# Products of the feed-forward blocks written as two on the two 64-column tiles of the TensorE array

### Which function is being tuned?

```python
# dense block, twice (HID = 384)
m = gelu(layernorm(x) @ w1 + b1) @ w2 + b2
x = x + m

# binary block: 5 groups of 6 tiles of 128 tokens, weights are signs
y = bitlinear(x, W1, b1)          # x @ sign(W1).T + b1, divided by its largest |y| in the group, clipped
z = bitlinear(gelu(y), W2, b2)
x = x + z

# experts: 4 experts, the top 2 weighted
gate = softmax(layernorm(x) @ gate_w + gate_b)     # top 2 kept and rescaled
for e in range(4):
    x = x + gate[:, e] * (gelu(h @ w1[e] + b1[e]) @ w2[e] + b2[e])
```

### Which lines change?

Each product listed is written as two: the first with columns 0 to 63 of the stationary operand into partitions 0 to 63 of the bank, the second with columns 64 to 127 into partitions 64 to 127. Each half has the whole moving operand. The semaphore is raised by the second half. The transposes and `keep_warm` stay as they were.

```diff
--- before.py
+++ after.py
@@ -128,6 +128,14 @@
     for _ in range(times):
         pe.matmul(out.rearrange("p (a c) -> p a c", c=P), k.identb[:], k.causal[:, None, :].broadcast_to([P, n, P]),
                   start=True, stop=True, skip_group_check=True)
+
+
+def halves(pe, out, weights, moving, **flags):
+
+    for i in range(2):
+        columns = slice(64 * i, 64 * i + 64)
+        last = pe.matmul(out[columns], weights[:, columns], moving, **flags)
+    return last
 
 
 def exists(n, steps):
@@ -725,8 +733,8 @@
                     after(pe, s["x"], n)
                     for t in range(4):
                         for j in range(KH):
-                            last = pe.matmul(bank[7][:, t * C:(t + 1) * C], G[slot][:, j, t * P:(t + 1) * P], w["w2"][:, j, :],
-                                             start=(j == 0), stop=(j == KH - 1))
+                            last = halves(pe, bank[7][:, t * C:(t + 1) * C], G[slot][:, j, t * P:(t + 1) * P], w["w2"][:, j, :],
+                                          start=(j == 0), stop=(j == KH - 1))
                     last.then_inc(s["down"], 1)
 
                 def body(n, slot, first):
@@ -740,7 +748,7 @@
                     pe.wait_ge(s["hT"], n + 1)
                     after(pe, s["gelu"], KH * (n - 1))
                     for j in range(KH):
-                        pe.matmul(bank[3 * slot + j][:], w["w1"][:, j * P:(j + 1) * P], k.hT[slot][:], start=True, stop=True).then_inc(s["up"], 1)
+                        halves(pe, bank[3 * slot + j], w["w1"][:, j * P:(j + 1) * P], k.hT[slot][:], start=True, stop=True).then_inc(s["up"], 1)
                 pairs(pe, steps, body)
                 down(steps - 1, 1)
 
@@ -1353,7 +1361,7 @@
                 for i in range(2):
                     u = 2 * j + i
                     after(pe, s["h"], 6 * g + u - 3)
-                    pe.matmul(bank[2 + u % 4][:, 0:half], w1T[:, j * P:(j + 1) * P], hT[:, i * half:(i + 1) * half], start=True, stop=True).then_inc(s["up"], 1)
+                    halves(pe, bank[2 + u % 4][:, 0:half], w1T[:, j * P:(j + 1) * P], hT[:, i * half:(i + 1) * half], start=True, stop=True).then_inc(s["up"], 1)
 
         def down(g):
             pe.wait_ge(s["gelu"], KH * (g + 1))
@@ -1361,8 +1369,8 @@
             after(pe, s["ar2"], g)
             for t in range(GT):
                 for j in range(KH):
-                    last = pe.matmul(bank[6 + t // 3][:, (t % 3) * C:(t % 3 + 1) * C], H[g % 2][:, j, t * P:(t + 1) * P], w2T[:, j, :],
-                                     start=(j == 0), stop=(j == KH - 1))
+                    last = halves(pe, bank[6 + t // 3][:, (t % 3) * C:(t % 3 + 1) * C], H[g % 2][:, j, t * P:(t + 1) * P], w2T[:, j, :],
+                                  start=(j == 0), stop=(j == KH - 1))
             last.then_inc(s["down"], 1)
 
         def tokens(g):
@@ -1374,7 +1382,7 @@
 
         def spread(i, b):
 
-            return pe.matmul(bank[b][:, half:half + P], am[:, i:i + 1].broadcast_to([P, P]), k.ident[:], start=True, stop=True)
+            return halves(pe, bank[b][:, half:half + P], am[:, i:i + 1].broadcast_to([P, P]), k.ident[:], start=True, stop=True)
 
         for g in range(GROUPS):
             last = pe.transpose(bank[1][0:C, g * k.g76:(g + 1) * k.g76], k.f1[:, g, :], k.ident[0:k.g76, 0:k.g76])
@@ -1980,14 +1988,14 @@
             pe.wait_ge(s["hT"], n + 1)
             after(pe, s["gate"], GATE * (n - 1) + 1)
             for t in range(4):
-                last = pe.matmul(bank[7][:, t * EXPERTS:(t + 1) * EXPERTS], k.hT[slot][:, t * P:(t + 1) * P], k.gw[:], start=True, stop=True)
+                last = halves(pe, bank[7][:, t * EXPERTS:(t + 1) * EXPERTS], k.hT[slot][:, t * P:(t + 1) * P], k.gw[:], start=True, stop=True)
             last.then_inc(s["gl"], 1)
 
         def up(n, e, slot):
             for j in range(KH):
                 v = KH * e + j
                 after(pe, s["gelu"], UP * n + v + 1 - NB)
-                pe.matmul(bank[v % NB][:], k.ew1[:, e, j * P:(j + 1) * P], k.hT[slot][:], start=True, stop=True).then_inc(s["up"], 1)
+                halves(pe, bank[v % NB], k.ew1[:, e, j * P:(j + 1) * P], k.hT[slot][:], start=True, stop=True).then_inc(s["up"], 1)
 
         def down(n, e):
             u = EXPERTS * n + e
@@ -1995,8 +2003,8 @@
             after(pe, s["acc"], 4 * (u - 1))
             for t in range(4):
                 for j in range(KH):
-                    last = pe.matmul(bank[4 + e % 2][:, t * C:(t + 1) * C], G[e % 2][:, j, t * P:(t + 1) * P], k.ew2[:, e, j, :],
-                                     start=(j == 0), stop=(j == KH - 1))
+                    last = halves(pe, bank[4 + e % 2][:, t * C:(t + 1) * C], G[e % 2][:, j, t * P:(t + 1) * P], k.ew2[:, e, j, :],
+                                  start=(j == 0), stop=(j == KH - 1))
             last.then_inc(s["down"], 1)
 
         tokens(0, 0)
```

### What did one profiled run look like?

How to read it: one execution, slowest core, us unless ns; L and a number is a source line. 1 busy time by engine, 2 the same in 40 slices (tenths; PEclk the granted TensorE clock), 3 DMA queues, 4 the chain that set the end, 5 groups by cost and what they waited for, 6 DMA issues and landing times. The chain is left out here.

```text
span 1243.8 us, 23469 instructions
## 1 busy us (share of the span) xinstructions
PE 1126.7 (91%) x8797; PEld 774.5 (62%) x8797; DVE 703.3 (57%) x2003; ACT 525.7 (42%) x855; POOL 395.0 (32%) x616
## 2 busy tenths in 40 slices
PE   5999988899989799999999986888898887999998
PEld 2677656577656566666666664665555544677776
DVE  3899633678724466666666664573556556323232
ACT  1666532466523343333333322444344322455453
POOL 4766463665363210101011204144001001254522
PEclk9999999799979899999999997787999998999999
DMA  6400000000000000000000000000000000000000
GB/s 123 83 2 2 2 1 0 1 2 1 1 1 0 1 1 1 1 2 1 1 1 1 1 1 1 1 1 1 1 2 1 2 1 1 1 13 7 14 7 14
DMA packets 28523, 9.32 MB, mean 7 GB/s; under 512 B 26689, under 2 KB 28416, under 8 KB 28416
## 3 DMA queue, kind: packets, MB, share of 16 engines
q1 hardware_dynamic: 25392, 6.95, 2.7%
q10 hardware_dynamic: 3024, 0.92, 0.4%
HBM read 6.29 MB, written 1.57 MB: 6 GB/s over the span
## 5 line engine op out<-in xcount | busy, mean ns | idle before, releaser
L156 POOL TENSOR_TENSOR ln_v<-MV,eps 128x2 f32<-128x2 f32 (+3 forms) x81 | 16.2, 200 | 421.4 <-PE bank L1133 243.5
L1195 ACT ACTIVATE fa_e<-bank 128x1024 f32<-128x1024 f32 x64 | 65.5, 1023 | 156.3 <-PE bank L1103 156.3
L1998 PEld LDWEIGHTS bank<-e_w,ex_G 128*128 128x128 f32 x768 | 90.6, 192 | 14.4 <-issue 14.4
L2113 DVE SCALAR_TENSOR_TENSOR X<-bank,ex_L,X 128x96 f32<-128x96 f32 x128 | 31.7, 310 | 114.6 <-PE bank L1998 108.8
L1247 DVE TENSOR_REDUCE fa_z<-bank 128x4 f32<-128x1024 f32 x64 | 77.9, 1217 | 25.3 <-PE bank L1085 23.3
L1990 PE MATMUL bank<-hT,e_w 96*128 96x512 f32 x192 | 91.4, 613 | 0.0
L2041 ACT ACTIVATE ex_G<-bank,e_b 128x512 f32<-128x512 f32 x96 | 64.4, 687 | 63.0 <-PE bank L1990 60.3
L1998 PE MATMUL bank<-e_w,ex_G 128*128 128x96 f32 x768 | 90.0, 274 | 0.0
L1845 DVE TENSOR_REDUCE ca_z<-bank 128x2 f32<-128x256 f32 x96 | 48.8, 551 | 48.9 <-PE bank L1572 48.8
L1103 PE MATMUL bank<-fa_a,fa_b 64*128 64x256 f32 x512 | 73.5, 406 | 1.1 <-DVE fa_a L1254 1.1
L159 POOL TENSOR_TENSOR ln_r<-ln_v,minus_half 128x2 f32<-128x2 f32 (+3 forms) x81 | 71.7, 886 | 0.0
(11 more groups left out here) (251 smaller groups left out, 2565.6 us busy)
## 6 DMA issues: line engine op xcount, KB each, us to landing
out_tokens<-X SPq DMA_DIRECT2D x8, 192.0 KB, 2.1
X<-in_x SPq DMA_DIRECT2D x14, 96.0 KB, 3.3
e_w<-in_L_ffn_w SPq DMA_DIRECT2D x2, 576.0 KB
bias0r<-in_L_conv_rpb_table ACTq DMA_DIRECT2D x16, 24.0 KB
m0w<-in_L_conv_mlp_w SPq DMA_DIRECT2D x2, 144.0 KB
m1w<-in_L_conv_w SPq DMA_DIRECT2D x2, 144.0 KB
f_w<-in_L_ffn_W SPq DMA_DIRECT2D x2, 142.5 KB
mixer<-in_mixer SPq DMA_DIRECT2D x1, 256.0 KB
```

What stands on the lines that cost most here:

```text
L1195: act.activation(E[v % 2][:], k.banks[:, b:b + 2, :].rearrange("p i (c q) -> p i c q", c=2), ACT.Exp).then_inc(s["exp"], 1)
L1998: last = pe.matmul(bank[4 + e % 2][:, t * C:(t + 1) * C], G[e % 2][:, j, t * P:(t + 1) * P], k.ew2[:, e, j, :], start=(j == 0), stop=(j == ...
```

### What were the times without the change?

| | |
|---|---|
| time before, median of 3 | 1242.63 us (1242.58 to 1251.63) |
| span of the profiled execution | 1243.8 us |
| TensorE matmul (PE) busy | 1126.7 us, 91% |
| TensorE weight load (PEld) busy | 774.5 us, 62% |
| VectorE, ScalarE, GpSimd busy | 703.3, 525.7, 395.0 us |
| stretch 1067 to 1243 us (experts): PE busy, granted clock | 172.22 of 176 us, 1.00 |
| stretch 300 to 420 us (mostly the second dense block): PE busy, granted clock | 103.38 of 120 us, 0.90 |
| stretch 790 to 880 us (mostly the binary block): PE busy, granted clock | 78.13 of 90 us, 0.85 |
| experts, up (L1990) | 192 records, 91.4 us |
| experts, down (L1998) | 768 records, 90.0 us |
| dense blocks, up (L743) | 96 records, 24.9 + 22.2 us |
| dense blocks, down (L728) | 384 records, 23.3 + 23.3 us |
| binary block, up (L1356) and down (L1364) | 60 and 180 records, 28.3 and 23.7 us |
| experts, gate (L1983) | 64 records, 7.8 us |

### What happened to the run time?

The kernel now needs 2.9% less time.

The changed kernel takes 1209.12 us (median of four runs, 1204.52 to 1211.3) against 1243.2 us for the kernel before on the same chip. The ratio is 0.9707 with a 95% interval of 0.968 to 0.9735, about 36 us less (the medians differ by 34). The prediction was 1223 us, faster. The profiled execution is the quickest of the four.

The account below looks back on a forecast made before the run. TensorE sets the pace, its down records bound by 128-column weight loads. Down products give back 35 us, the gate 2; tiling changes cost 12, waits 3 to 5: about 20 us less, 1223 us, between 1198 and 1260.

Parts of the forecast that it names:

- That two tiles work side by side, their loads hidden: In other stages six pairs took 1.44 us, 1.28 for columns; so pairs of halves overlap fully and their loads are hidden.
- The time of a pair: Down products: a pair of halves is bound by its columns, about 85 ns instead of 110 to 115.
- The term for all down products: 1,332 down records (768, 384 and 180) times 26 ns give back 35 us.
- The up products: Up products, 512 columns at 435 ns each, 2.61 us a group of six, gain nothing from halves.
- The changes of tiling: About 80 changes between transposes or keep_warm and the halves, at 0.16 us each, add 12 us.
- The losses to waits and to tiles out of step: 3 to 5 us lost to waits for GELU or binary-block maxima, or tiles out of step at 48 up groups.
- The gate: The gate's products, written as halves, give back some 2 us.
- The rival that made the kernel slower: Loads of halves not hidden: 133 ns a down pair, 480 an up pair, about 1300 us; slower by over 1%: 0.24.

### Why was the prediction right, and which terms it mis-sized?

**The main cause.** The kernel became 2.9% faster (1243.2 to 1209.12 us, ratio 0.9707) because the down products of the dense blocks, the binary block and the experts were bound by the load of 128 columns of weights and not by the 96 columns that they multiply. A group of 24 such records took 2.65 us, 110 ns each; as pairs of 64-column halves it takes 1.98 us, 82.5 ns a pair. With 32 such groups in the experts and 16 in the dense blocks, 0.67 us each are 32 us, and the binary block was 4.6 us shorter (a part of which can be the clock, 0.84 there instead of 0.81). It was shown from both sides: with 128 moving columns instead of 96, the whole products took hardly longer (1246.24 us, ratio 1.0009; 2.68 us a group), while the halves lost their gain (1241.04 us; 2.63 us a group). That this time is the load, and not a floor under every record of the whole array, is read from rows of the traces: transposes of the same width with the same 96 moving columns, whose load records last 141 ns instead of 192, follow each other at 82 ns; and the expert gate, with 4 moving columns, takes 105 ns a whole record but 55 ns a pair of halves. The Trainium skill, "TensorE: Matmul & The Clock Gate", section "LDWEIGHTS (loading the stationary operand)", says that the load time goes by the columns of the stationary operand and not by its rows. The trace agrees: load records last 192 ns for 128 columns and 137 for 64 with all 128 rows in use, and 193 for 128 columns with 16 rows.

**That two tiles work side by side, their loads hidden.** The prediction read this from groups of other stages that used such tiles already: six pairs with 256 moving columns took 1.44 us, of which their columns are 1.28. It held. With all halves of one tile written ahead of those of the other, 48 records took 3.78 us instead of 1.98, and the kernel 1289.92 us in one run. The halves save nothing by themselves: two of them in a row on one tile take some 160 ns, more than the 110 of a whole record. They save because the neighbouring instruction in the stream goes to the other tile.

**The time of a pair.** Forecast about 85 ns, measured 82.5. The term for all down products was 35 us, 1,332 records at 26 ns; at the measured 27.5 ns a record it is 37. This step was right.

**The up products.** Forecast to gain nothing: 2.61 us a group before, 2.57 after, 0.9 us in all in the experts' stage. Nearly right. But they aren't idle passengers: with the down products alone halved the kernel took 1221.6 us (ratio 0.9791), since each of 32 up groups of the experts then stood between two changes of tiling (4.91 us for an up and a down group instead of 4.56). With everything but the down products halved it took 1254.62 us, slower than before (ratio 1.0059).

**The changes of tiling: price right, cost wrong.** The prediction took 0.16 us for a change between the whole array and the 64-column tiles from one row (the 1.44 us above less 1.28). With the down products of every second tile of tokens whole again, two changes cost 0.33 us, 0.165 us each, and the kernel took 1254.94 us. That the two prices agree so closely is partly luck: at the prediction's own 0.85 ns a column the six pairs are 1.31 us, and 0.13 would be left. The Trainium skill, "TensorEngine Tiling (Array Packing)", section "Key Properties", says that changing the tiling mode, not just the tile, drains TensorE; the trace agrees, with these 0.165 us.

What was wrong was to charge it about 80 times, 12 us. In the experts' stage it falls due twice a step, around the transposes: 0.10 us on the down group before them, 0.14 on the transposes and 0.05 on the up group behind them, 8 x 0.29 = 2.3 us in all. In the dense blocks it falls due too (the up group takes 2.68 us to the transposes instead of 2.60), but there TensorE waits for the last GELU right after the transposes, 0.42 us before and 0.30 after in one step, and this wait hides both changes: up group, transposes and wait together take 3.59 us before and 3.58 after, the mean of two steps. A dense step fell by 0.73 us, from 6.34 to 5.60, which is all the pairs give back and more: the first records after the wait cost 0.10 us beyond the pace of the others before and 0.05 after. In the binary block TensorE waits too, for ScalarE and VectorE (7.0 us for the GELU of ScalarE alone), but the transposes ahead of a down group took 1.44 us instead of 1.28, so there some changes were paid; how many, the runs don't show, as the granted clock differed in this block (0.81 before, 0.84 after). So 2.3 us and a part of the binary block's share were paid where 12 were forecast. This is the step that failed, and it is most of the difference between the 20 us forecast and the 36 measured.

**The losses to waits and to tiles out of step.** 3 to 5 us were taken off, a guess without a row to carry it. TensorE's waits for GELU fell from 6.4 to 4.8 us in the dense blocks and rose from 5.4 to 7.0 in the binary block, so they cancel. Tiles out of step cost nothing that shows: an up and a down group together take 4.56 us, 2.57 + 1.99, with nothing added at the border.

**The gate.** Forecast 2 us, measured 8 x (0.84 - 0.44) = 3.2 us.

Put together, by rows of the two traces: 23.2 us in the experts (32 x 0.67 for the down products, 3.2 for the gate, 0.9 for the up products, less 2.3), 11.8 in the dense blocks (two of 5.9) and 4.6 in the binary block are 39.6 of the 41.1 us between the two profiled executions. The profiled execution after is the quickest of four runs; the ratio of the timed runs gives 36 us.

**The rival that made the kernel slower,** a load that isn't hidden, at 133 ns a pair, fell with the first group of the trace after: its pairs take 82.5 ns.

### What carries over to other kernels?

Read how fast records follow each other from the starts of groups, and compare it with the time of the moving columns at the rate of the longest records. Where float32 records with fewer than 128 moving columns stand at the time of a 128-column weight load (here 110 ns where 80 would do), writing each product as two 64-column halves, one right behind the other, brings them down to their columns; at 128 moving columns it brought nothing, and at 512 next to nothing (2.57 us a group instead of 2.61). Then keep the tiling: halve the neighbouring products as well, even those that gain nothing, and charge a change of tiling (0.165 us here) only where no wait of the engine already covers it.

### What did the hardware show beside this?

- The two tiles do not keep the order of the program between them. With one tile's halves written ahead of the other's, an up record of the first tile started at 1204.71 us, and three down records of the second tile, which stand before it in the program, at 1204.79 us and later. A round of up and down was 0.42 us shorter than the sum of the groups for it (2.58 + 3.84 at 80 ns a record is 6.42, measured 6.00).
- The load slows with the array's clock. In the binary block, at a granted clock of 0.50 (1.2 GHz), single records of the whole down products followed each other at 213 ns (785.7 to 787.9 us of the trace before) and pairs of halves at 160 ns (811.1 to 814.1 us after). At full clock it was 112 and 82.5: both about double, so the halves save nearly twice as much there.
- Very short halves: the 16 records of the gate, with 4 moving columns, took 0.44 us, 55 ns a pair, where 8 whole ones took 0.84 us, 105 ns each. The Trainium skill, "TensorE: Matmul & The Clock Gate", section "Wait — 56ns, not 53.3ns?", states a floor of about 25 ns between the starts of two matmuls. Between the two tiles this trace differs: the second half of a pair started 6 or 7 ns after the first, and the next pair followed 58 ns after this one.
